# One GpSimd product in a four-layer kernel: tensor_scalar with a column becomes tensor_tensor with the column repeated

## The chip, the cores and the metric

One core of a Trainium2 chip. The metric is the device time of one execution of the whole kernel in microseconds (us); lower is better. The engines are PE (TensorE, matrix products and transposes), DVE (VectorE), ACT (ScalarE), POOL (GpSimd) and SP (SyncE, which issues the DMAs).

## The reference

The input x has 16 sequences of 256 tokens by 256 channels. It goes through four layers in turn, each conditioned on a 512-wide row per sequence: layer 0 holds two selective state-space scans (one forward, one over the flipped sequence), layer 1 one more (a Mamba block with a convolution), layer 2 softmax attention with 16 heads, layer 3 linear attention with 8 heads. The change is in the scans. Cut to what matters, each of the three is:

```
dlt, Bm, Cm = split(u @ Wdbc.T, [R, R + N])             # R = 64, N = 16 states
delta = softplus(dlt @ Wdt.T + bdt)                     # (b, t, e), e = 512 channels
dA  = exp(delta[..., None] * A)
dBu = delta[..., None] * Bm[:, :, None, :] * u[..., None]
h   = dA_t * h + dBu_t                                  # over t = 256 tokens
y   = sum over n of h[..., n] * Cm[..., n]              # then + u * Dp
```

Everything is float32.

## The kernel before

A prologue loads the weights, computes all conditioning rows and folds some weights. Then comes the main part, in which the sequences run through the four layers as a pipeline: while the scans of sequence b run, PE, ACT and DVE also do the projections, norms and attention of its neighbours.

The work of the scans is cut into **units**. A unit is one sequence, one of the three scans (s), one of the 16 states (n) and one half of the channels (hh, two blocks of 128). There are 16 x 3 x 16 x 2 = 1536 units, 96 to a sequence. The main part counts **ticks**; a steady tick holds one unit. `Between` and the table `PLACES` say at which tick of a sequence's period of 96 each piece of the other work is issued, by hand; inside its engine every instruction runs in that order.

The unit u goes through these steps:

- ACT `scale_a` (line 649) and POOL `scale_p` (line 658) make dbut, the product of the state's column of B (bcm, one number per token, tokens on partitions) and dut (delta times u, 128 tokens by 256 channels). ACT makes the first 128 tokens, POOL the second. dbut has four buffers (NDBU); POOL is issued three units ahead (P_AHEAD).
- PE `spread_b` (line 574) transposes the four 128x128 blocks of dbut into the PSUM tile ps_b, two units ahead. It waits for both halves, and for the scan two units before it.
- ACT `decays` (line 639) makes decay, the exponentials.
- DVE `scan` (line 678) runs h = decay * h + ps_b along 2 x 256 columns into hst, which has three buffers. It waits for g of the unit three before.
- POOL (line 693) multiplies hst by the state's row of C (c_bc, loaded by SP with one DMA for two units) into g, three buffers; it waits for the scan, for the DMA, and for PE to have used g three units before.
- PE `sum_states` (line 602) adds g, transposed, into the PSUM tile ps_y, two ticks later.

So POOL's queue is dbut of unit u+3, g of unit u, dbut of unit u+4, g of unit u+1, and so on; in the main part it has nothing else. In `prep_vector`, DVE multiplies delta by u for a whole scan (line 882), 48 times in all.

Of the kernel before, what the change touches and what calls it, by code (L numbers as in the profile page):

```python
# [9 lines left out]
ALU = mybir.AluOpType  # L10
# [3 lines left out]
P = 128  # L14
# [11 lines left out]
HALF = EB // 2  # L26
# [28 lines left out]
NDBU, NHST, NG, NPT = 4, 3, 3, 2  # L55
# [121 lines left out]
def build(nc, dram, out):  # L177
    with ExitStack() as ctx:
        def sb(name, shape, dt=F32):
            return ctx.enter_context(nc.sbuf_tensor(name, shape, dt))  # L180
# [4 lines left out]
        S = {n: ctx.enter_context(nc.semaphore(n)) for n in SEMS}  # L185
# [42 lines left out]
        with ExitStack() as pro:  # L228
            stage_sems, S = S, dict(zip(FIRST, S.values()))
# [183 lines left out]
        S = stage_sems  # L413
# [4 lines left out]
        dut = [sb(f"dut{s}", [P, TB, E]) for s in range(3)]  # L418
        bcm = [sb(f"bcm{s}", [P, TB, N]) for s in range(3)]
# [5 lines left out]
        dbut = sb("dbut", [P, NDBU, TB, HALF * P])  # L425
# [82 lines left out]
        class Scans:  # L508
# [143 lines left out]
            def scale_p(self, pool, u):  # L652

                self.begins(pool, u, "dut_sb", 2)
                b, s, n, hh = self.units[u]
                if u >= NDBU:
                    pool.wait_ge(S["b_full"], u - NDBU + 1)
                nc.gpsimd.tensor_scalar(dbut[:, u % NDBU, 1, :], dut[s][:, 1, hh * HALF * P:(hh + 1) * HALF * P],  # L658
                                        bcm[s][:, 1, n:n + 1], 1.0, ALU.mult, ALU.mult).then_inc(S["dbu_p"], 1)

            def vector(self, dve, tick):
                for t in range(TICKS):
# [1090 lines left out]
```

## Time and profile before

| | |
|---|---|
| median of three runs | 3589.7 us (3588.79 to 3598.76) |
| profiled execution | 3589.7 us, span 3588.0 us |
| busy in the span | PE 3198.4 us, ACT 2915.4, DVE 2779.8, POOL 2676.8 |
| mean granted clock of PE | 0.96 of full speed |

The span reaches from the first to the last instruction. The main part is in a steady state from about 640 to 3120 us; ahead of that lies the prologue (POOL's first dbut is at 118.6 us) and the filling of the pipeline, behind it the draining. Busy times are of each engine by itself and overlap.

### The profile page before, as it was taken

The page shows a single profiled execution, that of the slowest core. Times are in us where ns is not written, and L with a number is a line of the kernel's source. Part 1 is how long each engine was busy: PE and PEld are TensorE (multiplying, and loading weights), DVE is VectorE, ACT ScalarE, POOL GpSimd, SP SyncE. Part 2 cuts the span into 40 slices and gives each one's busy share as a digit, 9 for nine tenths or more (in the row PEclk, how much of TensorE's full clock was granted, in tenths as well). Part 3 has the DMA queues.
Part 4 walks back from the last instruction along what each step waited for, and adds up shares of the span by engine and source line. Part 5 has one row for each costly group of instructions (what it writes and reads, how often), then busy time and mean ns, then how long its engine had stood idle before and what let it go on. Part 6 is the DMA issues. An engine that isn't in the chain of part 4 may idle for free.

```text
span 3588.0 us, 64650 instructions
## 1 busy us (share of the span) xinstructions
PE 3198.4 (89%) x22078; PEld 2649.4 (74%) x22078; DVE 2779.8 (77%) x3590; ACT 2915.4 (81%) x6624; POOL 2676.8 (75%) x3087
## 2 busy tenths in 40 slices
PE   6677889999999999999999999999999999897875
PEld 2566667787887878787887878787887878785643
DVE  1468788798897979798897979798897979792621
ACT  1668888899898998889898998988999989883522
POOL 0478988888797878888797888888887878790500
PEclk8899999999999999999999999999999999996966
DMA  4122222222121222222221222222221222220100
GB/s 176 57 63 79 87 73 77 77 64 92 59 94 58 89 64 81 76 61 92 63 93 57 86 70 84 72 62 89 66 92 58 94 62 79 67 74 17 46 0 11
DMA packets 140951, 257.08 MB, mean 72 GB/s; under 512 B 15921, under 2 KB 33329, under 8 KB 140225
## 3 DMA queue, kind: packets, MB, share of 16 engines
q1 hardware_dynamic: 140626, 252.95, 22.3%
q8 instruction: 179, 2.93, 0.3%
q14 instruction: 146, 1.20, 0.1%
HBM read 233.16 MB, written 5.05 MB: 66 GB/s over the span
## 4 chain that ended last, share of the span: by engine, by line
PE 46%; ACT 31%; DVE 11%; issue 5%; POOL 4%; DMA 0%; DVEq 0%; POOLq 0%; ACTq 0%; SPq 0%
ACT decay L639 12%; PE ps_b L574 9%; PE ps_y L602 8%; ACT dbut L649 6%; DVE hst L678 5%; PE ps_x L771 4%; PE ps_v L765 3%; POOL g L693 3%; PE ps_x L765 3%; PE ps_x L1276 2%; PE ps_v L771 2%; PE ps_v L790 2%; ACT pT L1355 2%; PE ps_x L774 2%; PE ps_x L1301 2%
## 5 line engine op out<-in xcount | busy, mean ns | idle before, releaser
L693 POOL TENSOR_TENSOR g<-hst,c_bc 128x512 f32<-128x512 f32 x1536 | 1972.8, 1285 | 523.5 <-PE ps_y L602 421.8
L678 DVE TENSOR_TENSOR_SCAN hst<-decay,ps_b 128x512 f32<-128x512 f32 x1536 | 1822.6, 1208 | 348.0 <-PE ps_b L574 200.0
L639 ACT ACTIVATE decay<-delta,acoef 128x256 f32<-128x256 f32 x3072 | 1378.0, 498 | 20.9 <-DVE hst L678 20.6
L574 PE MATMUL ps_b<-ident,dbut 128*128 128x128 f32 x6144 | 941.0, 276 | 157.3 <-DVE hst L678 73.9
L602 PE MATMUL ps_y<-ident,g 128*128 128x128 f32 x6144 | 937.9, 275 | 22.6 <-ACT u L965 19.2
L658 POOL TENSOR_SCALAR dbut<-dut,bcm 128x256 f32<-128x256 f32 x1536 | 771.4, 502 | 191.5 <-ACT dut L864 191.5
L574 PEld LDWEIGHTS ps_b<-ident,dbut 128*128 128x128 f32 x6144 | 702.6, 142 | 231.7 <-ACT dbut L649 124.7
L602 PEld LDWEIGHTS ps_y<-ident,g 128*128 128x128 f32 x6144 | 730.5, 141 | 147.5 <-issue 53.7
L649 ACT ACTIVATE dbut<-dut,bcm 128x256 f32<-128x256 f32 x1536 | 767.1, 500 | 12.8 <-PE ps_b L574 9.0
L1355 ACT ACTIVATE pT<-ps_x 128x1024 f32<-128x1024 f32 x128 | 129.5, 1012 | 72.1 <-PE ps_x L1311 62.7
L1301 PE MATMUL ps_x<-qT,kT 18*128 18x256 f32 x1024 | 159.5, 432 | 18.3 <-ACT pT L1355 15.9
L1384 DVE TENSOR_REDUCE mxt<-ps_x 128x4 f32<-128x1024 f32 x128 | 153.6, 1200 | 18.2 <-PE ps_x L1276 18.2
L1276 PE MATMUL ps_x<-kT,qT 17*128 17x256 f32 x1024 | 149.7, 410 | 7.5 <-DVE mxt L1384 5.4
L1301 PEld LDWEIGHTS ps_x<-qT,kT 18*128 18x128 f32 x1024 | 95.3, 200 | 58.2 <-ACT pT L1355 29.3
L765 PE MATMUL ps_v<-xt_a,weights 128*128 128x256 f32 x512 | 133.0, 394 | 3.7 <-DVE yg L1080 2.4
L765 PE MATMUL ps_x<-xt_x,weights 128*128 128x256 f32 x512 | 133.0, 390 | 2.3 <-ACT xt_x L1331 2.2
L771 PE MATMUL ps_v<-weights,yg 128*128 128x256 f32 x512 | 128.8, 391 | 2.1 <-DVE yg L1036 1.3
L790 PE MATMUL ps_v<-u,weights 128*112 128x256 f32 x384 | 97.7, 391 | 25.5 <-ACT u L1137 24.6
L628 ACT ACTIVATE xm<-ps_y 128x512 f32<-128x512 f32 x64 | 38.2, 597 | 98.9 <-PE ps_y L602 98.8
L1276 PEld LDWEIGHTS ps_x<-kT,qT 17*128 17x128 f32 x1024 | 90.0, 189 | 37.5 <-issue 22.6
L871 DVE SCALAR_TENSOR_TENSOR delta<-ps_v,delta 128x512 f32<-128x512 f32 x96 | 64.3, 670 | 67.1 <-ACT delta L852 67.1
L771 PE MATMUL ps_x<-weights,xt_a 128*128 128x256 f32 x384 | 107.3, 405 | 5.2 <-DVE kmax L1541 1.9
(192 smaller groups left out, 4000.5 us busy)
## 6 DMA issues: line engine op xcount, KB each, us to landing
c_bc<-c_rows SPq DMA_DIRECT2D x768, 256.0 KB, 3.2
rows_bc<-mod_rows SPq DMA_DIRECT2D x16, 384.0 KB, 4.2
ada_w<-in_ada_w_dram SPq DMA_DIRECT2D x1, 5120.0 KB
weights<-in_weights_dram SPq DMA_DIRECT2D x1, 4832.0 KB, 36.0
x<-in_x_dram SPq DMA_DIRECT2D x16, 256.0 KB, 3.7
x0p<-x SPq DMA_DIRECT2D x16, 256.0 KB, 2.3
xr<-x SPq DMA_DIRECT2D x16, 256.0 KB, 2.3
x<-x SPq DMA_DIRECT2D x16, 256.0 KB, 3.6
```

What stands on the lines that cost most here:

```text
L574: last = nc.tensor.matmul(ps_b[:, u % 2, e * T + t * P:e * T + (t + 1) * P], dbut[:, u % NDBU, t, e * P:(e + 1) * P], ident[:, :], is_tran ...
L602: last = nc.tensor.matmul(ps_y[:, t, e * P:(e + 1) * P], g[:, u % NG, e, t * P:(t + 1) * P], ident[:, :], is_transpose=True, start=False, ...
L639: last = nc.scalar.activation(decay[:, u % (DA_AHEAD + 2), e, :], delta[s][:, eb, :], ACT.Exp, scale=acoef[:, s, eb, n:n + 1])
L649: nc.scalar.activation(dbut[:, u % NDBU, 0, :], dut[s][:, 0, hh * HALF * P:(hh + 1) * HALF * P], ACT.Copy, scale=bcm[s][:, 0, n:n + 1]).th ...
L658: nc.gpsimd.tensor_scalar(dbut[:, u % NDBU, 1, :], dut[s][:, 1, hh * HALF * P:(hh + 1) * HALF * P], bcm[s][:, 1, n:n + 1], 1.0, ALU.mult, ...
L678: nc.vector.tensor_tensor_scan(line(hst[:, u % NHST, :, :].rearrange("p e t -> p (e t)")), line(decay[:, u % (DA_AHEAD + 2), :, :].rearran ...
L693: nc.gpsimd.tensor_tensor(g[:, u % NG, :, :], hst[:, u % NHST, :, :], c_bc[:, k % NCB * CHUNK + n % CHUNK, :].unsqueeze(1) .broadcast_to([ ...
L765: last = nc.tensor.matmul(dst, weight[:, k, m0:m0 + m], rhs[:, k, :], start=(k == 0), stop=(k == kb - 1))
L771: last = nc.tensor.matmul(dst, lhs[:, k, t * P:(t + 1) * P], weight[:, k, :], start=(k == 0), stop=(bias is None and k == kb - 1))
L1276: last = nc.tensor.matmul(bank(ps_x, j, TB)[:, q, :], qT[r:r + DH2 + 1, hb, q * P:(q + 1) * P], kT[r:r + DH2 + 1, hb, :], start=True, stop ...
L1301: last = nc.tensor.matmul(bank(ps_x, j % 2, 2)[:, j // 2, :], kT[r:r + DH2 + 2, hb, m * P:(m + 1) * P], qT[r:r + DH2 + 2, hb, :], start=Tr ...
L1355: nc.scalar.activation(pT[:, :, :, :].rearrange("p a t n -> p (a t n)"), ps_x[:, 0:2, :].rearrange("p a n -> p (a n)"), ACT.Exp).then_inc( ...
```

## The change

POOL's product for dbut used tensor_scalar: each element times a per-partition column and then times 1.0. Now it uses tensor_tensor: the second operand is the same column of bcm, read through a pattern that repeats it over the 256 columns, and there is one multiplication. The values written are the same; nothing else differs.

```diff
@@ -655,8 +655,8 @@
                 b, s, n, hh = self.units[u]
                 if u >= NDBU:
                     pool.wait_ge(S["b_full"], u - NDBU + 1)
-                nc.gpsimd.tensor_scalar(dbut[:, u % NDBU, 1, :], dut[s][:, 1, hh * HALF * P:(hh + 1) * HALF * P],
-                                        bcm[s][:, 1, n:n + 1], 1.0, ALU.mult, ALU.mult).then_inc(S["dbu_p"], 1)
+                nc.gpsimd.tensor_tensor(dbut[:, u % NDBU, 1, :], dut[s][:, 1, hh * HALF * P:(hh + 1) * HALF * P],
+                                        bcm[s][:, 1, n:n + 1].broadcast_to([P, HALF * P]), ALU.mult).then_inc(S["dbu_p"], 1)
```

## Rows read from the trace of the kernel before

**Rows 1.** The page's busy time of each engine, its share and instructions.

```profile
PE 3198.4 (89%) x22078; PEld 2649.4 (74%) x22078; DVE 2779.8 (77%) x3590; ACT 2915.4 (81%) x6624; POOL 2676.8 (75%) x3087
```

**Rows 2.** The chain that ended last: share of the span by engine.

```profile
PE 46%; ACT 31%; DVE 11%; issue 5%; POOL 4%; DMA 0%; DVEq 0%; POOLq 0%; ACTq 0%; SPq 0%
```

**Rows 3.** Waits, whole span: who waited for whom, us in total, times, longest.

```profile
POOL g L693 <- PE ps_y L602: 421.8, 329, 8.3
...
PE ps_b L574 <- POOL dbut L658: 57.1, 104, 2.0
...
DVE hst L678 <- POOL g L693: 37.9, 85, 0.9
```

**Rows 4.** Timeline of POOL: start us, duration us, instruction.

```profile
187.42 0.47 POOL L658 TENSOR_SCALAR dbut<-dut,bcm 128x256 f32<-128x256 f32 x1
187.87 1.27 POOL L693 TENSOR_TENSOR g<-hst,c_bc 128x512 f32<-128x512 f32 x1
189.12 0.47 POOL L658 TENSOR_SCALAR dbut<-dut,bcm 128x256 f32<-128x256 f32 x1
```

**Rows 5.** POOL in windows: length, busy (instructions), clock, DMA share, GB/s.

```profile
160.00:240.00 80.00, 80.00 (x93) 1.00 0.23 73
...
360.00:460.00 100.00, 98.85 (x115) 1.00 0.28 87
580.00:640.00 60.00, 58.30 (x67) 1.00 0.31 96
1862.00:1882.00 20.00, 18.99 (x23) 1.00 0.33 108
1982.00:2042.00 60.00, 55.33 (x64) 1.00 0.29 96
3180.00:3220.00 40.00, 38.16 (x46) 1.00 0.27 83
...
2002.00:2012.00 10.00, 10.00 (x13) 1.00 0.17 58
...
2032.00:2042.00 10.00, 10.00 (x13) 1.00 0.39 118
```

**Rows 6.** Waits from 160 to 240 us: us in total, times, longest.

```profile
PE ps_b L574 <- POOL dbut L658: 14.1, 23, 0.6
DVE hst L678 <- POOL g L693: 12.6, 27, 0.8
```

**Rows 7.** One steady batch: busy of PE, PEld, DVE, ACT, POOL.

```profile
1842.00:2042.00 200.00, 189.13 (x1373) 160.70 (x1373) 173.16 (x225) 180.88 (x413) 167.59 (x193) 1.00 0.24 76
```

**Rows 8.** POOL's groups by shape: busy us, mean ns of one; idle before.

```profile
L693 POOL TENSOR_TENSOR g<-hst,c_bc 128x512 f32<-128x512 f32 x1536 | 1972.8, 1285 | 523.5 <-PE ps_y L602 421.8 <-DVE hst L678 38.9 <-issue 28.2
L658 POOL TENSOR_SCALAR dbut<-dut,bcm 128x256 f32<-128x256 f32 x1536 | 771.4, 502 | 191.5 <-ACT dut L864 191.5
L290 POOL MEMSET mxt<- 128x1024 f32 x1 | 1.0, 951 | 0.1
L294 POOL TENSOR_SCALAR_AFFINE_SELECT blockmask<-blockmask 128x128 f32<-128x128 f32 x1 | 0.3, 313 | 0.1
...
L292 POOL MEMSET blockmask<- 128x128 f32 x1 | 0.2, 205 | 0.1
```

**Rows 9.** One line's durations, ns: min/median/max, first and last start.

```profile
L658 POOL TENSOR_SCALAR dbut<-dut,bcm x1536: 467/479/1486, 118.6 to 3387.8; 128x256 f32<-128x256 f32 x192
...
L693 POOL TENSOR_TENSOR g<-hst,c_bc x1536: 1256/1276/2250, 133.5 to 3391.9; 128x512 f32<-128x512 f32 x192
```

**Rows 10.** DVE's product at L882, its durations; timeline beside one dbut.

```profile
L882 DVE TENSOR_TENSOR pT<-delta,u x48: 1193/1202/2803, 113.2 to 3295.4; 128x1024 f32<-128x1024 f32 x48
...
1932.56 1.20 DVE L882 TENSOR_TENSOR pT<-delta,u 128x1024 f32<-128x1024 f32 x1
...
1932.61 1.49 POOL L658 TENSOR_SCALAR dbut<-dut,bcm 128x256 f32<-128x256 f32 x1
```

## The prediction, made before the change was run

> **What bounds the kernel now.** I read the page's shares first, then the chain that ended last, then the waits, and last GpSimd's occupancy by stretch, because GpSimd (POOL) is the only engine that the change touches. The reader should see in the shares [rows 1] that nobody is idle: PE is busy 89% of the span, ACT 81%, DVE 77%, POOL 75%. In the chain [rows 2] POOL holds 4% against PE's 46%. Taken alone those two say that POOL has a quarter of its time to spare. The waits [rows 3] say it less simply: POOL waits 421.8 us for PE to free a g buffer (so it is mostly up to three units ahead), yet PE waited 104 times for dbut from POOL and DVE 85 times for a g. So there are stretches where POOL is the slow one. One of them can be read instruction by instruction [rows 4]: dbut, g, dbut, with no idle time between; the two dbuts start 1.70 us apart, about the sum of one dbut and one g. From 160 to 240 us POOL is busy 80.00 of 80 us [rows 5], and there PE waits 23 times for dbut and DVE 27 times for g [rows 6]. In a steady batch, 200 us for 96 units [rows 7], PE is busy 189 of 200 and POOL 168, but POOL's 168 are uneven: two 10 us pieces are full [rows 5].
>
> **The change, part by part.** It removes 1536 TENSOR_SCALAR on POOL, 128x256, each a column of bcm times dut and then times 1.0. It adds 1536 TENSOR_TENSOR of the same output, whose second operand is the same column repeated 256 times. Nothing is moved; the waits, the semaphores, the DMAs and the other engines' instructions stay. The only term is the price of one against the other, and then how much of it reaches the end.
>
> *The price of the old form*: median 479 ns, mean 502 [rows 8, 9].
>
> *The price of the new form.* No 128x256 TENSOR_TENSOR is on POOL in the trace. The nearest row is g, the same operation at twice the columns: median 1276 ns [rows 9]. POOL's memsets fix a constant: 951 ns for 1024 columns and 205 for 128 [rows 8] make 0.833 ns a column and 98 ns beside them. Take the 98 off and the rows make a ladder by operands read: none (memset) 0.83 ns a column; one (affine_select, (313-98)/128 = 1.68; the old dbut, (479-98)/256 = 1.49); two (g, (1276-98)/512 = 2.30). The new dbut reads two: 98 + 256 x 2.30 = 687 ns, 208 more than now. This is my value. Bounds from rows: if g had no constant at all, half of 1276, 638 ns, +159. If g's slope were only that of the old dbut and all the rest of its 1276 a constant (1276 - 512 x 1.49 = 513), 513 + 256 x 1.49 = 894 ns, +415. Below: if a repeated column isn't read again for each element, the price is that of one operand, 479, +0; and as the new form has one arithmetic step where the old has two, it could even fall toward the memset's rate, 98 + 256 x 0.83 = 310 ns, -169. I take 687 because the ladder goes by operands and g is the same operation on the same engine, next to it in the queue.
>
> The Trainium skill (GPSIMD Engine Reference, Performance versus the Vector engine) gives a two-operand add of 2048 columns as 4497 ns and lays the cost on two operand streams that share one read port. As an estimate, the line through that figure and g's row is 2.10 ns a column with a constant of 202 ns, so 739 ns for 256 columns, +260; the sum below would be about 120 us by it. The trace agrees that g is dearer by the column than the old dbut (2.30 against 1.49).
>
> *What of it lies beside other work.* 1536 x 0.208 = 319 us more POOL work. Spread evenly nothing would show: a steady batch's 168 us of POOL would become 168 + 96 x 0.208 = 188 of 200, with PE's 189 still ahead [rows 7]. But POOL can only be ahead by three g buffers and four dbut buffers, some three units or 6 us, so a stretch longer than that has to pay for itself. For each window I take busy + (instructions / 2) x 0.208 - length [rows 5]:
> 160 to 240: 80.00 + 9.7 - 80 = 9.7. 360 to 460: 98.85 + 12.0 - 100 = 10.8. 580 to 640: 58.30 + 7.0 - 60 = 5.3. The start makes 25.8.
> Steady batch: 1862 to 1882: 18.99 + 2.4 - 20 = 1.4; 1982 to 2042: 55.33 + 6.7 - 60 = 2.0; the other windows of 20 us in it have room. That is 3.4. Cut into 10 us, nine windows run over, and sum to 6.0 (the two full ones give 10.00 + 1.35 - 10 = 1.35 each). The truth should lie between, since buffers bridge 6 us and not 20; I take 4.7. The stretch 640 to 3120 holds 12.4 batches of 200 us: 58.3.
> End: 3180 to 3220: 38.16 + 4.8 - 40 = 2.9.
> Sum: 25.8 + 58.3 + 2.9 = 87 us.
>
> *Who is late next.* In POOL's queue g of unit u stands directly behind dbut of unit u+3. A late dbut holds the PE transposes into ps_b, and behind them, in order, everything PE has to do in that tick; a late g holds PE's sums, the DVE scan three units on (its hst buffer), and SP's load of c_bc, which waits on g six units back. I cost the last at nothing: the c_bc load only starts later by as much as its reader does.
>
> *The port.* POOL's dbut took 1.49 us where DVE multiplied two SBUF tiles at L882, and L882, 1202 ns at the median, took up to 2803 [rows 10]: they hold each other up. There are 48 L882; each can meet a dbut that is 0.21 longer, at most 10 us, and most of that lands on waits already counted. Nothing is added for it. The granted clock in the full windows is 1.00 [rows 5, 7], so there is none to gain; if PE idles more it might fall, which I also leave at nothing.
>
> The profiled execution took 3589.7 us with a span of 3588.0, and 3589.7 is the median too. 3589.7 + 87 = 3677.
>
> **The rivals.**
> *Slack takes nearly all of it.* The chain gives POOL just 4% [rows 2], and 421.8 us of waiting for PE [rows 3] is more than the 319 added. Then only where somebody waited for POOL already does a dbut count: (104 + 85) x 0.208 = 39 us as the most, 104 x 0.208 = 22 as the least; 30 us, 3620. Against it: those waits are counted only where the wait is visible, while in the full windows every unit pays, 9.7 us in the first 80 us alone.
> *The new form costs like the old* (the repeated column is not fetched again): +0 x 1536, 3590. For it: one stream of real data only. Against: g's second operand also comes from a pattern that repeats (c_bc over two halves) and it isn't cheap.
> *POOL becomes the bound everywhere*: the upper price, +0.415. A steady batch is then 167.6 + 96.5 x 0.415 = 207.6 us of POOL, at least 7.6 over, 12.4 x 7.6 = 94; the start 19.3 + 22.7 + 12.2 = 54; the end 7.7; 156 as the least and, with the unevenness, perhaps 20 us a batch, 310. Between: 3800 or so. Against it: it needs a constant of 513 ns where memsets show 98.
> *Faster.* The single arithmetic step decides the price, not the operands: 310 ns, -169. The 189 units for which PE or DVE waited get it back, 189 x 0.169 = 32 us: 3558. It decides from a dbut of about 0.42 us, where 189 x 0.06 passes 11 us. Against it: g, with one arithmetic step too, is the dearest by the column.
>
> **How the numbers follow.** Likeliest (price near 687, full stretches pay): 0.68, 3677 us. Its own range: with +159 the same windows give 7.4 + 8.0 + 3.7 for the start, about 2.7 a batch (33) and 1.8 for the end, so 54 us, 3644; with a price halfway to the upper bound (+300) the start gives 38, a batch 7.4 by the 20 us windows and perhaps 11 by the short ones, 9 x 12.4 = 112, the end 5, so 155 us, 3745. Slack takes it: 0.10, 3620. POOL bound everywhere: 0.10, 3800. No change: 0.08. Faster: 0.04. A range of 8 in 10 leaves out no change, faster and the far part of the bound case: 3620 to 3760. About 0.3% (11 us) is what a measurement of this kernel tells from no change. Slower: 0.68 + 0.10 + 0.10 = 0.88; same 0.08; faster 0.04.
>
> **What would show each step.** In the profile after: the mean of the line of dbut (L658) near 0.69 to 0.71 us; POOL busy up from 2677 by some 300 us, to about 83% of a longer span; g's own row unchanged at 1.28. A steady batch of about 205 us where it is 200, and a first stretch (160 to 240 now) about 10 us longer. PE's wait for dbut and DVE's for g well above 57.1 and 37.9 us; POOL's wait for PE down from 421.8; PE's share near 87%, with its busy time the same. In the chain, POOL's share well over 4%. Wrong would be: dbut's row at 0.48 or below (the ladder fails), a dbut of 0.69 with batches still 200 us (the slack took it), or batches whose length grows by nearly all of 96 x 0.208 = 20 us (then POOL's lead was worth less than the windows say, and 3677 is too low).

## The result, and the profile after

| | before | changed |
|---|---|---|
| median | 3593.4 us (3588.79 to 3598.76) | 3705.1 us (3687.96 to 3718.88) |
| ratio | 1 | 1.0306, 95% interval 1.0272 to 1.0340 |

The change makes the kernel slower by 3.1%, some 110 us; 87 were forecast. The runs of before are one more than those shown ahead of the prediction.

The page of the changed kernel: busy time and share of each engine, the chain by engine, and GpSimd's (POOL's) two groups.

```profile
PE 3242.9 (87%) x22078; PEld 2674.0 (72%) x22078; DVE 2851.3 (77%) x3590; ACT 2921.7 (79%) x6624; POOL 2833.8 (76%) x3087
...
PE 48%; ACT 22%; DVE 11%; POOL 6%; issue 6%; DMA 0%; SPq 0%; POOLq 0%; DVEq 0%; ACTq 0%
...
L693 POOL TENSOR_TENSOR g<-hst,c_bc 128x512 f32<-128x512 f32 x1536 | 1976.1, 1287 | 482.2 <-PE ps_y L602 349.0
...
L658 POOL TENSOR_TENSOR dbut<-dut,bcm 128x256 f32<-128x256 f32 x1536 | 972.4, 633 | 190.7 <-ACT dut L864 190.7
```

Against [rows 1, 8]: dbut went from a mean of 502 to 633 ns, so POOL has 201 us more of it; g is as it was (1285 to 1287). POOL's busy time rose by only 157 us, because the two forms overlap differently with their neighbours in the queue: from the start of one dbut to the start of the g behind it 0.57 us pass where it was 0.44, and from g to dbut 1.23 where it was 1.25 (medians over the starts of the two lines). A unit takes 1.80 us of a full queue where it took 1.69: **0.11 us more**. VectorE (DVE), which the change doesn't touch, is busy 71 us longer. That was not forecast, and the experiments go after it.

The waits of the changed kernel over the span: who waited for whom, us in total, times, longest.

```profile
POOL g L693 <- PE ps_y L602: 349.0, 268, 8.5
...
PE ps_b L574 <- DVE hst L678: 110.3, 98, 6.2
...
DVE hst L678 <- POOL g L693: 54.9, 112, 0.9
```

Against [rows 3]: POOL waits less for PE, DVE waits a little more for g, but PE's wait for dbut did not rise (35.9 us in 74 times, 57.1 in 104 before). What rose is PE's wait for the scan on DVE, 73.9 us before.

One batch of 96 units, in windows (columns as in [rows 7]):

```profile
1900.90:2106.50 205.60, 189.98 (x1372) 160.48 (x1371) 177.14 (x225) 180.99 (x414) 177.64 (x193) 1.00 0.24 74
```

It is 205.6 us long where it was 200 [rows 7], with PE's work the same.

The two profiled executions differ by 121 us (3709.0 against 3588.0). Cut at the same units, the 160th and the 1408th of 1536, they read (length, busy of PE, PEld, DVE, ACT, POOL, granted clock, DMA share, GB/s), before:

```profile
0.00:448.10 448.10, 324.48 (x1904) 250.96 (x1904) 257.03 (x294) 292.99 (x682) 279.01 (x336) 0.91 0.27 92
448.10:3038.70 2590.60, 2434.11 (x17578) 2070.55 (x17578) 2232.95 (x2853) 2329.04 (x5332) 2176.76 (x2496) 1.00 0.24 75
3038.70:3588.00 549.30, 439.82 (x2596) 327.91 (x2596) 289.82 (x447) 293.33 (x614) 221.01 (x257) 0.82 0.12 37
```

and changed:

```profile
0.00:469.00 469.00, 329.75 (x1904) 255.42 (x1904) 268.16 (x295) 294.63 (x683) 293.87 (x335) 0.90 0.26 88
469.00:3136.10 2667.10, 2459.55 (x17578) 2081.05 (x17578) 2281.57 (x2852) 2332.34 (x5330) 2305.41 (x2497) 0.99 0.24 73
3136.10:3709.00 572.90, 453.60 (x2596) 337.52 (x2596) 301.56 (x447) 294.70 (x613) 234.52 (x257) 0.80 0.12 36
```

The start pays 21 us, the middle 76.5 and the end 23.5. PE's busy time rises in all three although its instructions are the same; the granted clock, below, has to do with that.

Where in a batch do its 5.6 us lie? From the starts of the scans (line 678) I took the time of each part of the batch, and its excess over the same part in the kernel before (its batch from 1640 us on, 199.5 us long), in us, as the mean of the 13 batches of the middle. Units are counted from unit 64 of each 96, the one whose scan starts at 1640 us. The first of the 13 still belongs to the filling; the other 12, the full batches, alone give 1.9, 0.1, 0.1, 0.2 and 4.0 in the changed kernel.

| kernel | units 0 to 12 | 12 to 40 | 40 to 56 | 56 to 80 | 80 to 96 | sum |
|---|---|---|---|---|---|---|
| before | 0.2 | -0.3 | 0.2 | -0.3 | 0.0 | -0.2 |
| changed | 2.3 | -0.2 | -0.1 | 0.0 | 3.7 | 5.7 |

Two places pay, the rest next to nothing. The first begins where POOL's queue was full in the kernel before; in the second POOL was busy for 91% of the time there. In the second something else happens too. The changed kernel's timeline there, DVE (start us, duration us):

```profile
1867.53 1.21 DVE L678 TENSOR_TENSOR_SCAN hst<-decay,ps_b 128x512 f32<-128x512 f32 x1
1868.66 4.76 DVE L751 TENSOR_SCALAR xn_a<-rows_bc,mv,nrm 128x256 f32<-128x256 f32 x2
1873.33 1.21 DVE L678 TENSOR_TENSOR_SCAN hst<-decay,ps_b 128x512 f32<-128x512 f32 x1
```

and POOL in the same time:

```profile
1868.70 0.64 POOL L658 TENSOR_TENSOR dbut<-dut,bcm 128x256 f32<-128x256 f32 x1
1869.27 1.30 POOL L693 TENSOR_TENSOR g<-hst,c_bc 128x512 f32<-128x512 f32 x1
1870.49 0.64 POOL L658 TENSOR_TENSOR dbut<-dut,bcm 128x256 f32<-128x256 f32 x1
1871.07 1.30 POOL L693 TENSOR_TENSOR g<-hst,c_bc 128x512 f32<-128x512 f32 x1
1872.29 0.65 POOL L658 TENSOR_TENSOR dbut<-dut,bcm 128x256 f32<-128x256 f32 x1
1874.62 1.28 POOL L693 TENSOR_TENSOR g<-hst,c_bc 128x512 f32<-128x512 f32 x1 [1.68 <-DVE hst L678]
```

Read them together. DVE's normalisation (line 751, the second norm of layer 3, two instructions of some 0.4 us each) starts at 1868.66, when POOL is already busy with a g, and doesn't end before POOL has gone through five instructions and has nothing left to do. Only then the scan follows, at 1873.33, and POOL's next g waits 1.68 us for that scan. POOL kept DVE out, and so in the end itself. In the kernel before the same two instructions at the same unit get through after one g:

```profile
1811.21 1.21 DVE L678 TENSOR_TENSOR_SCAN hst<-decay,ps_b 128x512 f32<-128x512 f32 x1
1812.34 1.74 DVE L751 TENSOR_SCALAR xn_a<-rows_bc,mv,nrm 128x256 f32<-128x256 f32 x2
1814.00 1.21 DVE L678 TENSOR_TENSOR_SCAN hst<-decay,ps_b 128x512 f32<-128x512 f32 x1
```

PE pays for it as well, and twice. Its windows behind the hold (columns as above):

```profile
1868.00:1874.00 6.00, 5.38 (x37) 4.29 (x35) 6.00 (x4) 4.70 (x12) 4.94 (x6) 1.00 0.00 0
1874.00:1878.00 4.00, 1.54 (x11) 1.36 (x12) 3.97 (x5) 2.47 (x7) 2.33 (x3) 0.93 0.00 0
1878.00:1884.00 6.00, 6.00 (x25) 4.67 (x25) 4.79 (x6) 4.80 (x8) 2.70 (x4) 0.50 0.40 135
```

and the same four transposes ahead of it and behind it:

```profile
1869.75 0.60 PE L574 MATMUL ps_b<-ident,dbut 128*128 128x128 f32 x4
1877.53 1.09 PE L574 MATMUL ps_b<-ident,dbut 128*128 128x128 f32 x4 [1.77 <-DVE hst L678]
```

PE first waits for the late scan and is busy 1.54 of 4 us; then its granted clock is at the lower of its two levels, 1.2 GHz in place of 2.4, and the transposes take 1.09 us where they took 0.60.

With the clock in view the 12 full batches of the changed kernel fall into three kinds at units 80 to 96. In two the pair of line 751 was hardly held (0.82 and 1.36 us, each at most one POOL instruction), and they pay 1.6 and 1.5 us. In six it was held for 4.4 us and the clock stayed at 2.4 GHz: 2.7 to 4.1 us, 3.6 on average. In four it was held and the clock fell behind it: 5.8 us each. So of the 48 us that these places cost together about 18 are paid without a hold (1.5 in each of the twelve), 21 come with the hold (3.6 less 1.5, in ten), and 9 with the clock behind it (5.8 less 3.6, in four).

Over the whole run, this line's durations (ns: min/median/max) before, and then changed:

```profile
L751 DVE TENSOR_SCALAR xn_a<-rows_bc,mv,nrm x32: 404/482/1719, 808.6 to 3575.8; 128x256 f32<-128x256 f32 x32
```

```profile
L751 DVE TENSOR_SCALAR xn_a<-rows_bc,mv,nrm x32: 400/615/4433, 843.7 to 3696.7; 128x256 f32<-128x256 f32 x32
```

In the changed kernel 19 DVE instructions take over 3 us, 12 of them this one, and a product at line 882 takes 5.79 us. In the kernel before there is none; the longest is 2.80 [rows 10]. So there are two theories. **A**: the length of POOL's queue, in the stretches where it is full. **B**: the new form keeps DVE out of something that the two engines share, and that is the larger part. The split by batches is one trace's; the runs test it.

### The profile page after: what moved, and what is told of

Read it like the earlier page. It is cut to its first block, busy times and chain, and to the rows that moved or that the text cites. A ratio compares the mean times of both kernels' runs of the same rounds, so it can differ in the third digit from the quotient of the medians.

```text
span 3709.0 us, 64650 instructions
## 1 busy us (share of the span) xinstructions
PE 3242.9 (87%) x22078; PEld 2674.0 (72%) x22078; DVE 2851.3 (77%) x3590; ACT 2921.7 (79%) x6624; POOL 2833.8 (76%) x3087
## 4 chain that ended last, share of the span: by engine, by line
PE 48%; ACT 22%; DVE 11%; POOL 6%; issue 6%; DMA 0%; SPq 0%; POOLq 0%; DVEq 0%; ACTq 0%
PE ps_b L574 10%; PE ps_y L602 9%; ACT decay L639 8%; POOL g L693 5%; DVE hst L678 4%; PE ps_x L771 4%; ACT dbut L649 4%; PE ps_x L1276 3%; PE ps_x L765 3%; PE ps_v L765 3%; PE ps_x L1301 2%; PE ps_v L771 2%; PE ps_x L774 2%; PE ps_v L790 2%; ACT pT L1355 2%
## 5 line engine op out<-in xcount | busy, mean ns | idle before, releaser
L693 POOL TENSOR_TENSOR g<-hst,c_bc 128x512 f32<-128x512 f32 x1536 | 1976.1, 1287 | 482.2 <-PE ps_y L602 349.0
L574 PE MATMUL ps_b<-ident,dbut 128*128 128x128 f32 x6144 | 951.9, 278 | 241.4 <-DVE hst L678 110.3
L658 POOL TENSOR_TENSOR dbut<-dut,bcm 128x256 f32<-128x256 f32 x1536 | 972.4, 633 | 190.7 <-ACT dut L864 190.7
```

Of the source, the lines that this page charges most:

```text
L574: last = nc.tensor.matmul(ps_b[:, u % 2, e * T + t * P:e * T + (t + 1) * P], dbut[:, u % NDBU, t, e * P:(e + 1) * P], ident[:, :], is_tran ...
L658: nc.gpsimd.tensor_tensor(dbut[:, u % NDBU, 1, :], dut[s][:, 1, hh * HALF * P:(hh + 1) * HALF * P], bcm[s][:, 1, n:n + 1].broadcast_to([P, ...
L693: nc.gpsimd.tensor_tensor(g[:, u % NG, :, :], hst[:, u % NHST, :, :], c_bc[:, k % NCB * CHUNK + n % CHUNK, :].unsqueeze(1) .broadcast_to([ ...
```

## The experiments

**Prices.** The prediction's ladder (98 ns and 2.30 ns a column) was off, so the forms were measured alone.

> The kernel before, with GpSimd instructions added in the prologue: first one at a time (each waits for the one ahead) the products of 128, 256 and 512 columns as tensor_scalar with a column, as tensor_tensor with the column repeated, and as tensor_tensor with a full second tile, and the form of g; then four queues without idle time while VectorE makes 3 copies and 3 two-tile products of 512 columns: (1) only the old 256-column form, (2) the old form and g in turn, (3) the new form and g in turn, (4) only the new form. Ladder of the prediction: new form 98 + 2.30 a column (393, 687, 1276 ns), the same with a repeated column as with a full tile. Measured in the changed kernel it is 615, so either the repeated column is a little cheaper than a full tile (then the full tile shows near 687 and g's form stays 1276) or g's two-level pattern is what costs more (then both 256-column tensor_tensor show 615 and the full 512 one under 1276). For VectorE: if it can take the shared port only when GpSimd leaves it, its instructions are held for whole GpSimd instructions in queues 3 and 4 (several us each), and get in at the next boundary in queues 1 and 2. The rival says that the port matters equally little in all four: the same durations in each, at most one GpSimd instruction added.

Of its edit, the three products that are compared (lines 309 to 311; the rest is left out here):

```diff
+                            done(nc.gpsimd.tensor_scalar(mo[:, 0:w_], ma[:, 0:w_], mb[:, 0:1], 1.0, ALU.mult, ALU.mult))
+                            done(nc.gpsimd.tensor_tensor(mo[:, 0:w_], ma[:, 0:w_], mb[:, 0:1].broadcast_to([P, w_]), ALU.mult))
+                            done(nc.gpsimd.tensor_tensor(mo[:, 0:w_], ma[:, 0:w_], mb[:, 0:w_], ALU.mult))
```

POOL's groups by shape (busy us, mean ns of one):

```profile
L311 POOL TENSOR_TENSOR mo<-ma,mb 128x512 f32<-128x512 f32 x3 | 3.8, 1262 | 0.2
L310 POOL TENSOR_TENSOR mo<-ma,mb 128x512 f32<-128x512 f32 x3 | 3.1, 1039 | 0.2
L311 POOL TENSOR_TENSOR mo<-ma,mb 128x256 f32<-128x256 f32 x3 | 2.2, 723 | 0.2
L309 POOL TENSOR_SCALAR mo<-ma,mb 128x512 f32<-128x512 f32 x3 | 2.1, 691 | 0.3
L310 POOL TENSOR_TENSOR mo<-ma,mb 128x256 f32<-128x256 f32 x3 | 1.8, 612 | 0.3
L309 POOL TENSOR_SCALAR mo<-ma,mb 128x256 f32<-128x256 f32 x3 | 1.4, 478 | 0.3
```

From 256 to 512 columns tensor_scalar grows by 213 ns (0.83 a column, constant 265), the repeated column by 427 (1.67, constant 185), the full tile by 539 (2.11, constant 184). The second stream is dearer by the column, as the ladder said, but the constants are two to three times the memset's 98, and a repeated column is cheaper than a tile. The form of g took 1263 ns, as the full tile, so its two-level pattern costs nothing.

In the four queues DVE's two-tile product of 512 columns took 0.84 us beside the old form and 0.98 beside the new one. Its copies took 0.43 us at the start of a queue and 1.38 while POOL alternated with g, with the old form and with the new one alike. These rows are DVE's in the queue of old form and g, and then in that of new form and g:

```profile
44.25 0.43 DVE L406 COPY md<-md 128x512 f32<-128x512 f32 x1 [8.62 <-POOLq L329]
44.71 0.84 DVE L407 TENSOR_TENSOR md<-md 128x512 f32<-128x512 f32 x1
45.59 1.38 DVE L406 COPY md<-md 128x512 f32<-128x512 f32 x1
...
56.90 0.98 DVE L407 TENSOR_TENSOR md<-md 128x512 f32<-128x512 f32 x1
57.91 1.38 DVE L406 COPY md<-md 128x512 f32<-128x512 f32 x1
```

A copy waits for the end of POOL's running instruction in both. The rival of that expectation was nearer: a hold over several instructions did not show in these short queues.

**Length without the form.**

> Length without the new form: the kernel before, its tensor_scalar kept, and behind each one three memsets of 8 columns into a small scratch tile, so that GpSimd's queue holds about 0.1 to 0.15 us more for each unit, as much as the new form adds (0.12 us from start to start) but without a second operand stream. Theory A (only the length of GpSimd's work counts, in the stretches where its queue is full): 1.025 to 1.035 of before, as the change itself (1.031). Theory B (the new form's second stream holds VectorE off the shared port, and that is the larger part): at most 1.015.

With PADS, PADN, PADW = 6, 3, 8:

```diff
+                for j in range(PADN):
+                    nc.gpsimd.memset(pad[:, u % PADS, j * PADW:(j + 1) * PADW], 0.0)
```

Ratio 1.0212 (1.0190 to 1.0234), with 0.115 us more of the queue for each unit (0.557 from dbut to g against 0.443). Theory A asked for 1.025 or more, B for 1.015 or less; neither holds. A unit of the full queue takes 1.81 us here and 1.80 in the changed kernel, and yet the changed kernel is 0.9% slower.

**Fewer memsets.**

> The kernel before with one memset of 8 columns behind each dbut (three in the run before, 0.115 us from start to start, 1.021): about 0.04 us more of GpSimd's queue for each unit. By length in proportion 1.007. If below a threshold the slack takes it, 1.000 to 1.003.

> Two short memsets behind each dbut, between the run with one (1.0044) and with three (1.0212). In proportion to queue time from start to start (about 0.077 us): 1.013. If slack is used up at a threshold: near 1.010.

With one, 1.0044 (1.0030 to 1.0058); with two, 1.0072 (1.0050 to 1.0095); with three the 1.0212. The cost of length is not in proportion: 0.4% for the first memset, 0.3% for the second, 1.4% for the third, at about 0.04 us each. A part of the jump is PE's clock. In every kernel here but the one-step form below the batches at units 40 to 56 are of two kinds: with the clock at 2.4 GHz throughout their excess is 0.5 us at the most, and where it falls to 1.2 GHz for a while it is 1.4 us or more. In the profiled executions the clock fell there in 4 of the 12 full batches of the kernel before, in 6 with one memset, in 3 with two and in 11 with three; with three, units 40 to 56 cost 2.1 us a batch, with two 0.1. That is 23 of the 44 us by which these two executions differ. Why the third memset brings it on is not shown.

**The form without length.**

> The new form without length: tensor_tensor as in the change, but after the first four units over 176 of the 256 columns only, which by the separate prices (185 ns and 1.67 a column) takes 479 ns, as the old form. It leaves 80 columns of each GpSimd half of dbut unwritten (stale), so its output isn't the reference's. Theory A: 1.000, within 0.3%. Theory B: 1.015 or more.

Here NARROW is 176, and the end of the removed call is left out:

```diff
-                nc.gpsimd.tensor_scalar(dbut[:, u % NDBU, 1, :], ...
+                m = HALF * P if u < NDBU else NARROW
+                nc.gpsimd.tensor_tensor(dbut[:, u % NDBU, 1, 0:m], dut[s][:, 1, hh * HALF * P:hh * HALF * P + m],
+                                        bcm[s][:, 1, n:n + 1].broadcast_to([P, m]), ALU.mult).then_inc(S["dbu_p"], 1)
```

```profile
L660 POOL TENSOR_TENSOR dbut<-dut,bcm 128x176 f32<-128x176 f32 x1532 | 772.0, 504 | 73.9 <-ACT dut L866 73.9
```

The same 504 ns as the old form's 502 [rows 8]; from start to start a unit of the full queue takes 1.67 us, 0.02 less than before. Ratio 1.0044 (1.0026 to 1.0061): the form costs something beside its length, but far from B's 1.015. Its trace has two products held for 4.7 and 5.3 us in the start, where the kernel before has none over 2.8, and none of line 751's over 1.37.

**A short instruction between.**

> The changed kernel with one memset of 8 columns behind each new dbut, so that two tensor_tensor never stand next to each other in GpSimd's queue. In the changed kernel VectorE's two-tile product (line 882) once took 5.79 us beside six such instructions. Theory B: VectorE gets in at the memset, the longest such waits go, and the time falls below the changed kernel's, 1.02 or less. Theory A: 0.04 us more of GpSimd for each unit, 1.035 to 1.045.

```profile
L754 DVE TENSOR_SCALAR xn_a<-rows_bc,mv,nrm x32: 395/944/4635, 850.4 to 3716.6; 128x256 f32<-128x256 f32 x32
```

Ratio 1.0337 (1.0305 to 1.0368), not below 1.0306. The normalisation (line 751, here 754) was still held for 4.6 us, in 8 of the 16 sequences where it was 12. A memset in the queue doesn't let DVE in; this part of B falls. In the timeline above DVE's instruction ends 0.15 us after POOL has run out of work. This run shows the clock's part best: with the hold, units 80 to 96 cost 6.0 to 7.8 us, each time with PE at 1.2 GHz for a while behind it; without, 0.4 to 1.7 us and 2.4 GHz throughout.

**Without the held instructions.**

> The kernel before without the two VectorE tensor_scalar of 128x256 that scale the second norm of layer 3 (line 751 into xn_a, 32 instructions in all, 27.7 us busy): they are left out, so its output isn't the reference's. It is the base for the next run. Expected 0.993 to 1.000 of before.

> The changed kernel without the same two instructions. In it they are held 4.4 us in most batches (63.9 us busy), until GpSimd runs out of scans, and the scan behind them is late. If this waiting makes the part that length doesn't explain (about 1% of 3.1%), the ratio of this run to the one without them of the kernel before is 1.018 to 1.023. If the waiting lies in slack, the ratio stays at 1.028 to 1.034.

> The kernel before with three short memsets behind each dbut (it took 1.021), and without the two VectorE instructions of the second norm of layer 3, as in the two runs before (output not the reference's). With the old form they were held little (32.5 us busy against 27.7 of before and 63.9 of the changed kernel). If length and the held instructions are two separate causes, leaving them out saves as much as it did in the kernel before, 0.4%: 1.016 to 1.018, above the 1.011 of the changed kernel without them by nothing that length explains. If it falls to 1.011 as well, the two are one cause and the form of the instruction is of no account.

```diff
-            norm_scale(dve, b, "d2", plain(q3, xn_a)).then_inc(S["yn_3"], 1)
+            dve.wait_ge(S["inv_d2"], nth("inv_d2", b, 1))
+            nc.vector.engine_nop().then_inc(S["yn_3"], 1)
```

All three kernels leave the normalised values uncomputed.

| without them | ratio to before | over the first row | as a whole kernel |
|---|---|---|---|
| kernel before | 0.9958 (0.9941 to 0.9975) | 1 | 1 |
| changed kernel | 1.0110 (1.0089 to 1.0131) | 1.0153 | 1.0306 |
| with three memsets | 1.0077 (1.0053 to 1.0101) | 1.0119 | 1.0212 |

Half of the 3.1% is gone with 32 instructions that take 27.7 us of DVE in the kernel before. The table of the batch says where (excess in us as above):

| kernel | units 0 to 12 | 12 to 40 | 40 to 56 | 56 to 80 | 80 to 96 | sum |
|---|---|---|---|---|---|---|
| before, without them | 0.4 | -0.2 | 0.3 | -0.1 | -0.9 | -0.6 |
| changed, without them | 2.5 | -0.1 | 0.0 | 0.0 | -0.3 | 2.1 |
| three memsets | 1.8 | 0.0 | 1.7 | -0.1 | 1.1 | 4.5 |
| three memsets, without them | 1.9 | -0.2 | 0.4 | -0.1 | -0.3 | 1.6 |
| 176 columns | 1.2 | -0.3 | 0.4 | -0.3 | -0.1 | 0.9 |

Of the 3.7 us at units 80 to 96, 0.6 are left against the same cut in the kernel before (-0.3 against -0.9), and the 2.3 at the start of the batch stay. But the kernel with memsets also gained 0.9% over the kernel before's own gain, and in it there was no long hold:

```profile
L755 DVE TENSOR_SCALAR xn_a<-rows_bc,mv,nrm x32: 388/842/1986, 832.2 to 3653.7; 128x256 f32<-128x256 f32 x32
```

So a hold is not needed for the two instructions to cost time where DVE and POOL both have little to spare. Most of that extra gain lies elsewhere, at units 40 to 56: PE's clock fell there in 11 of 12 batches with the two instructions, and in 2 without them. What PE's clock gives back and what the instructions cost are mixed in these ratios, in the changed kernel too: its granted clock was 0.951 as a whole and 0.957 without them, where the kernel before had 0.960 and 0.958. So the 1.5% is the price of the pair's meeting a longer queue, the clock included, and not of the hold alone.

**One tick later.**

> The changed kernel with those two instructions issued one tick later (83 for 82 in VectorE's places of layer 3), nothing left out. If the wait is a matter of meeting a full stretch of GpSimd's queue, one tick later meets another point of it: the 4.4 us waits may go and the time fall by up to 1%, 1.020 to 1.025. If the queue is full there too, 1.031 as the changed kernel, or a little more, since PE waits for the result at its tick 84.

> The kernel before with the two instructions one tick later, control for the same move in the changed kernel (1.031 to 1.026). If that gain came from a shorter hold, nothing is to be gained here, where there is no hold: 0.999 to 1.003. If the move is better in itself, 0.995 to 0.997, and this is a version faster than both.

```diff
-        "DVE": (51, 54, 56, 60, 69, 69, 73, 75, 76, 82, 91),
+        "DVE": (51, 54, 56, 60, 69, 69, 73, 75, 76, 83, 91),
```

```profile
L751 DVE TENSOR_SCALAR xn_a<-rows_bc,mv,nrm x32: 401/406/4862, 845.9 to 3683.3; 128x256 f32<-128x256 f32 x32
```

Changed kernel 1.0259 (1.0239 to 1.0278), kernel before 1.0018 (1.0004 to 1.0032). The hold is now 3.06 us in 13 sequences and 4.86 in one, where it was 4.42 in 12. That a shorter hold made the gain is not shown: in the profiled executions the 12 full batches are no shorter with the move (an excess of 6.5 us each against 6.3), PE's clock fell behind the hold in all of them, and the 13 us between the two executions lie in the end of the run. It is no version to keep: it is above the kernel before.

**One arithmetic step less.**

> The kernel before with the second arithmetic step (times 1.0) left out of the tensor_scalar: one multiplication by the column. The separate prices show 265 ns for tensor_scalar beside its columns and 185 for tensor_tensor; if the 80 ns are the second step, dbut falls to about 0.40 us and by theory A the time to about 0.985 (80 ns against 136 that cost 3.1%, and less below than above, as fewer stretches stay full: 0.98 to 0.995). If the step is free the time is 1.000. Theory B says nothing of it beyond this.

```diff
-                                        bcm[s][:, 1, n:n + 1], 1.0, ALU.mult, ALU.mult).then_inc(S["dbu_p"], 1)
+                                        bcm[s][:, 1, n:n + 1], None, ALU.mult).then_inc(S["dbu_p"], 1)
```

```profile
L658 POOL TENSOR_SCALAR dbut<-dut,bcm x1536: 912/926/1992, 118.0 to 3706.3; 128x256 f32<-128x256 f32 x192
```

Ratio 1.0907 (1.0880 to 1.0935). Leaving out the multiplication by 1.0 doubles the instruction, 926 ns against 479. It also gives the far point of the curve: 0.445 us more of the queue cost 9.1%, 326 us. A batch's POOL work is then 96 x (0.89 + 1.25) = 205 us, more than the 200 that a batch took, and the batch takes 219: POOL has become the bound nearly everywhere, as the third rival had it for a price this high. With POOL's queue full most of the time, DVE's longest instruction was still only 2.82 us: a full queue alone does not make the long holds.

No kernel that computes the whole output was faster than the kernel before.

## Why the prediction came out as it did, step by step

**The bound and its place: right.** The average of 75% hid stretches with a full queue; the batch pays at units 0 to 12 and nothing at units 12 to 40 and 56 to 80, where POOL has room. What a full stretch costs was undersized: with the measured price the windows give 1.5 us a batch (below), and units 0 to 12 and the unheld batches at 80 to 96 show 1.9 and 1.5, 3.4 in all. The rival "slack takes nearly all" (3620) fell.

**The price: too high.** 687 ns (+208) against 615 at the median (+136), 0.11 us of queue. The step that made it too high was taking the repeated column for a second tile: it costs 1.67 ns a column and not 2.11. The constant from memsets was wrong as well, 98 ns where tensor_tensor has 184, but it leaned the other way: a full tile of 256 columns takes 723 ns, more than the ladder's 687. The estimate from the Trainium skill (GPSIMD Engine Reference, Performance versus the Vector engine), 739 ns, stands near the full tile's 723, whose slope of 2.11 is the estimate's 2.10; neither it nor the ladder foresaw the cheaper repeated column.

**The windows.** With the measured +0.131 in place of 0.208 the same sum gives 15 us for the start, 1.5 for a batch and 1 for the end, 35 us in all. What was measured is more everywhere. Units 160 to 1408 pay 76.5 us. In the start, from the g of unit 0 to that of unit 160, it is 22.2 us more in the changed kernel (317.9 before) and 16.1 with the memsets, and held DVE instructions are in both. The first two windows came out as forecast, 9.8 and 11.1 us for 9.7 and 10.8, and that was luck: at the measured price they would be 6.1 and 6.4, and a DVE product was held for 5.25 us in the one and for 5.79 in the other. The end, forecast at 2.9, is 23.5 us longer in the profiled execution. The two profiled executions without line 751's pair differ by 12.5 there, so the end's term was too small in any case; its size varies from execution to execution, and no run isolates it.

**The port: costed at nothing, and this is the step that failed.** "They hold each other up ... at most 10 us, and most of that lands on waits already counted": the row was read right [rows 10], but only for the 48 products of line 882, and each hold was taken as at most one dbut longer. A hold lasted through five POOL instructions, in 12 sequences, at a line that was not looked at. In the 12 full batches the place of these holds cost 48 us, some 21 of them with the hold, 9 with the clock behind it and 18 without either. The runs without these instructions put the whole of their part at 1.0306 against 1.0153, some 55 us.

**The clock: left at nothing, and it fell.** The prediction said that it might fall if PE idled more. Over the profiled executions PE spent 366 us at 1.2 GHz where it was 291, and its busy time rose by 44.5 us for the same instructions. As an estimate, 75 us at half the clock cost at most half of that, 37 us; where PE isn't what is late they cost less. The executions of the changed kernel show the same: the longest, 3726.5 us, had a granted clock of 0.947, the shortest, 3681.9, of 0.956.

So 87 us came from a price half too high and two missing terms, which partly made up for each other; 110 was measured. The likeliest case's own range (3644 to 3745) holds it for reasons that are partly not the stated ones.

**What the profile was to show.** POOL busy +300: it was +157. A batch of 205 us: 205.6. PE's wait for dbut well above 57.1: it fell to 35.9; PE waited for the scan instead (110.3 us, from 73.9), as it does when DVE is what is late. DVE's wait for g: 37.9 to 54.9, the right way. POOL's share of the chain "well over 4%": 6%. PE's share 87%, as said, but its busy time is not the same: 3242.9 us against 3198.4.

**What stays open.** Why POOL's queue lets DVE in at a boundary in one place (before, 1812) and not in another (changed, 1868) isn't known. With the old form and memsets there were holds of over 5 us in the start too, so it isn't the form alone; in the kernel before there were none over 2.8 us although its queue was full for 80 us, and none with the one-step form, whose queue was full most of the time. The 176-column run puts what the form costs by itself at about 0.4% here, and the comparison of the two kernels without line 751's pair, at nearly equal length, at 0.3% with overlapping intervals. So what the new form does to the holds, apart from the queue's length and the moment at which DVE's instruction meets it, is not separated.

The Trainium skill (GPSIMD Engine Reference, Key points) says that GpSimd shares its SBUF interfaces with VectorE, with contention for VectorE's instructions in a two-port mode or with two SBUF inputs. The trace agrees as far as it goes: the held ones are tensor_scalar, copies and products with two tiles in SBUF, while the 1536 scans, with one input in SBUF and one in PSUM, took 1223 ns at the most before and after. In which mode a held tensor_scalar or copy ran, no trace here shows.

## What to carry to other kernels

An instruction's price on one engine can be paid on another: where a queue on GpSimd is full, look at which VectorE instructions share its port and follow the longest of them, not their median, through the timeline. What it makes PE wait can cost a second time, in PE's clock: compare batches with the same granted clock. Take a price from a run of the same form at two sizes before building a sum on a ladder of other operations: constants here differed by a factor of three, and one operation less doubled the time. And when two errors cancel, the total says nothing; a table of the excess by place in a batch does.

## What was not expected of the hardware

On GpSimd, tensor_scalar with one step took 926 ns for 128x256 and with two steps, the second times 1.0, 479. VectorE's tensor_scalar of 128x256, 0.4 to 0.5 us when let alone, took up to 4.43 us beside GpSimd's queue in the changed kernel, and a product of 128x1024, 1.2 us when let alone, up to 5.79 us.
